# Second sum stage of a graph network: degree factors of all chunks from one-hot products

### What is the reference?

```python
for l in range(N_LAYERS):          # 3
    f1 = jax.nn.relu(x[row] @ nb_W[l] + nb_b[l])
    f2 = jax.nn.relu(x[col] @ self_W[l] + self_b[l])
    h = jax.nn.relu(jnp.concatenate([f1, f2], axis=1) @ att1_W[l] + att1_b[l])
    log_alpha = (h @ att2_W[l] + att2_b[l])[:, 0]
    mask = jnp.clip(jax.nn.sigmoid(log_alpha) * (ZETA - GAMMA) + GAMMA, 0.0, 1.0)
    rowsum = jax.ops.segment_sum(mask, row, num_segments=n) + 1e-06
    d_inv_sqrt = jnp.clip(rowsum ** (-0.5), 0.0, 10.0)
    vals = mask * d_inv_sqrt[row] * d_inv_sqrt[col]
    x = jax.ops.segment_sum(vals[:, None] * x[col], row, num_segments=n)
    out = out + x
```

### What was edited?

The list of looked-up chunks of the second sum stage becomes that of all 49 chunks, and the loop in which POOL fetched the factors of 19 chunks for that stage goes. The copy of the degree table to memory is written only in the first round.

```diff
-        LOOKUPS = [[c for c in range(NC1) if c not in BROUGHT], [c for c in range(NC1) if c not in BROUGHT], list(range(NC1))]
+        LOOKUPS = [[c for c in range(NC1) if c not in BROUGHT], list(range(NC1)), list(range(NC1))]
...
             for l in range(1, LAYERS):
-                if l == 2:
-                    g.wait_ge(signal("degrees_out"), 64)
-                    for i in range(len(BROUGHT)):
-                        bring_degrees(g, 1, i, top)
                 g.wait_ge(signal("table"), l)
...
                     sp.wait_ge(signal("r_val"), l + 1)
-                    for h in range(2):
+                    for h in range(0 if l else 2):
                         sp.dma_start(at(degree_d, 256 * h, [[512, COLS // 2], [1, 256]]), DEGR[h * (COLS // 2):(h + 1) * (COLS // 2)]).then_inc(signal("degrees_out"), 16)
```

### What does the profiler show before the change?

One profiled execution on the slowest core, in us unless ns is written; L12 is line 12 of the kernel. 1 busy time (PEld: TensorE's weight loads), 2 busy tenths in 40 slices (PEclk: granted clock), 3 DMA queues, 4 the chain that ended last, 5 costly groups with the idle time before them and its releaser, 6 DMA issues.

```text
span 3537.5 us, 33522 instructions
## 1 busy us (share of the span) xinstructions
PE 1671.9 (47%) x8938; PEld 1263.7 (36%) x8938; DVE 1980.5 (56%) x5467; ACT 1197.4 (34%) x2834; POOL 1878.2 (53%) x1863
## 2 busy tenths in 40 slices
PE   1146665662677724445444652126516311565553
PEld 0145554551455423333333431014405200353332
DVE  6757787888666534444443662128707411687554
ACT  0045554551344312222223651014518200354432
POOL 0076776767556566556565657740170677003665
PEclk9977778775788856666766775559858555797655
DMA  0034443440111131111211231013203200233442
GB/s 6 13 87 114 124 115 114 115 115 25 37 45 52 43 81 47 46 47 50 51 35 30 65 87 27 21 33 113 91 8 86 60 24 24 72 123 97 106 102 73
DMA packets 280383, 230.52 MB, mean 65 GB/s; under 512 B 158166, under 2 KB 210316, under 8 KB 280069
## 3 DMA queue, kind: packets, MB, share of 16 engines
q1 hardware_dynamic: 222725, 188.32, 18.8%
q0 software_dynamic: 57472, 40.06, 5.3%
HBM read 155.70 MB, written 84.44 MB: 68 GB/s over the span
## 4 chain that ended last, share of the span: by engine, by line
DVE 31%; another core or an unknown queue 27%; issue 13%; PE 10%; ACT 8%; DVEq 7%; DMA 2%; POOL 2%; SPq 1%; ACTq 1%
PE bank L1575 3%; DVE den L403 2%; DVE den L399 2%; DVE XC L587 2%; DVE dstat L391 2%; DVE regs L403 1%; DVE G L401 1%; DVE XC L577 1%; DVE G L386 1%; DVE den L1385 1%; DVE big L1719 1%; DVEq L385 1%; DVE stat L575 1%; ACT den L1479 1%
## 5 line engine op out<-in xcount | busy, mean ns | idle before, releaser
L1108 POOL DMA_INDIRECT big<-layer_rows,late x392 | 396.2, 1011 | 234.7 <-issue 118.7
L1115 POOL DMA_INDIRECT out<-G,scat_i x196 | 193.7, 988 | 318.8 <-DVE G L1414 260.5
L1999 POOL DMA_INDIRECT regs<-in_x,G x200 | 214.7, 1074 | 230.9 <-DVEq L1851 170.3
L1088 POOL DMA_INDIRECT G<-x_after_layer,own_i x196 | 199.0, 1015 | 190.2 <-DVE VS L1225 132.9
L1076 POOL DMA_INDIRECT late<-degree_factors,late x152 | 152.0, 1000 | 272.9 <-DMA degree_factors<-den 229.7
L2008 POOL DMA_INDIRECT regs<-in_x,G x200 | 220.8, 1104 | 136.8 <-DVE G L542 82.6
L682 POOL DMA_INDIRECT x_after_layer<-big,scat_i x200 | 196.9, 985 | 157.1 <-DVE big L851 101.1
L396 DVE RECIPROCAL bank<-dstat 128x8 f32<-128x8 f32 (+1 forms) x98 | 20.0, 204 | 431.7 <-issue 358.0
L1575 PE MATMUL bank<-regs,SQ 99*128 99x256 bf16 x1308 | 232.0, 349 | 58.5 <-issue 37.5
L1536 PE MATMUL bank<-big,regs 128*128 128x256 f32 x294 | 129.2, 531 | 261.7 <-issue 142.7
L1088 POOL DMA_INDIRECT G<-x_after_layer,far_i x196 | 198.1, 1011 | 62.6 <-issue 62.6
(11 more groups left out here) (425 smaller groups left out, 5305.4 us busy)
## 6 DMA issues: line engine op xcount, KB each, us to landing
den<-in_x SPq DMA_DIRECT2D x96, 256.0 KB
x_after_layer<-den SPq DMA_DIRECT2D x96, 256.0 KB
regs<-x_after_layer SPq DMA_DIRECT2D x96, 256.0 KB
out<-regs SPq DMA_DIRECT2D x96, 256.0 KB
XC<-row_of_far_degree SPq DMA_DIRECT2D x109, 128.0 KB
layer_rows<-TS SPq DMA_DIRECT2D x98, 128.0 KB
regs<-row_of_edge SPq DMA_DIRECT2D x83, 128.0 KB
regs<-sought SPq DMA_DIRECT2D x49, 196.0 KB
```

Of the source, the lines that this page charges most:

```text
L1088: g.indirect_dma_start(G[:, b, grp // 2, grp % 2, :], None, x1_d, bass.IndirectOffsetOnAxis(ap=ix[:, u:u + 1], axis=0), bounds_check=top, ...
L1108: ahead(g, l, REVERSED, lambda u, l=l: g.indirect_dma_start(far[:, tile_of(u // C, u % C), :], None, xt_d[l - 1], bass.IndirectOffsetOnAxi ...
L1115: g.indirect_dma_start(out, bass.IndirectOffsetOnAxis(ap=scat_i[1][:, u:u + 1], axis=0), SUM[b][:, k, :], None, bounds_check=top, oob_is_e ...
L1999: g.indirect_dma_start(GR[:, c % DEEP, k, 0, :], None, a["x"], bass.IndirectOffsetOnAxis(ap=own0[:, c * C + k:c * C + k + 1], axis=0), bou ...
```

### How fast was the old version?

| what | value |
|---|---|
| time of the kernel, median of 3 | 2740.86 us |
| the profiled execution: its span | 3537.5 us |
| DVE busy | 1980.5 us (56%) |
| POOL busy | 1878.2 us (53%) |
| PE busy | 1671.9 us (47%) |
| ACT busy | 1197.4 us (34%) |
| waits in the chain that ended last put down to "another core or an unknown queue" | 27% |

### Faster or slower?

New time over old: 1.0083, so slower.

The changed kernel takes 2766.01 us (median of 4 runs, 2760.57 to 2767.48) against 2742.19 us of the kernel before, measured beside it (4 runs, 2736.95 to 2749.91). The ratio is 1.0083, with a 95% interval of 1.0063 to 1.0104: the change costs 0.83%, about 24 us.

What follows compares the result with a forecast made beforehand. It took the second sum stage to set the end: 200 us against about 150 plus 8 gave about 40 us gain in the trace, 15 to 30 without the profile, hence 2717 us, range 2688 to 2754.

Steps and rivals of the forecast that it cites:

- The other engines almost stand still while POOL issues its fetches: Second sum stage: during POOL's 76 fetches, only some six of 49 chunks are through by 2660 us in the trace.
- DVE held up by POOL's descriptor work: Second sum stage: one of two offered readings of why DVE is busy for only 3.3 of 60 us.
- the late landing of the fetches: Second sum stage: the other reading of DVE's idle time, said to go with the change equally well.
- Without the profile POOL is probably quicker, at 1.0 us a fetch: Second sum stage: 1.0 us a fetch instead of 1.3 shrinks the hole by 23 us, leaving 15 to 30 us gain.
- 49 lookups take about 150 us and the start some 8: Changed second sum stage: length from about 3 us a lookup chunk on DVE or ACT, against 200 us before.
- the 95 us window: Second sum stage after POOL's fetches: some 43 chunks go by in 95 us, ACT busy for 85 and DVE for 78.
- Each of 19 lookups adds 1.65 us to DVE and 1.45 to ACT: Second sum stage: added work per new lookup, about 1.65 us on DVE, 1.45 on ACT, 12 products on PE.
- The stage lies on the path that sets the end: Second sum stage, some 200 us in the trace: everything behind it waits for its last stored row.
- The way to the other side: Second sum stage: hole only in the profiled execution, stage 135 us before, 155 after, about 2761 us; slower given chance 0.18.
- the 38 us hole: Second sum stage: gap in the trace between DVE's small product of chunk 4 at 2584.3 us and the next scan.

### Why was the prediction wrong?

**The main cause of the outcome.** In the second sum stage every looked-up chunk takes 2.62 us of DVE (four masked sums, a product, a scan), a fetched one 0.78; on ACT it is four scalings, a copy and two passes of 0.72 us, against the scalings and the copy. With 30 lookups and 19 fetched chunks the stage took 114.8 us, and in its middle 80 us ACT was busy for 76.0 and DVE for 66.7. With 49 lookups it takes 138.7 us, with ACT busy for 77.7 and DVE for 77.2 of 80. The 23.9 us between them are the loss, 2742 to 2766 us. What the change took away, POOL's 76 fetches of 1.3 us, ran beside the others and held nobody up. In the changed kernel DVE sets the pace: 49 x 2.62 us are 128 of the 138.7, and its instructions make 91% of the chain in those 80 us. It is not the only limit: with DVE's masked sums of the 19 chunks left out the kernel took 2767.4 us, with the chain mostly on ACT, and with ACT's passes left out too 2766.0, since the loop through PE's in-order queue of products and transposes then takes 2.61 us a chunk. Conversely, DVE's masked sums added to the kernel before brought it to 2770.6 us, ACT's passes to 2773.1 and PE's products to 2770.5, though at a lower clock of PE (0.73, 0.72 and 0.85 in the middle of the stage, against 0.98), so that for PE the full price stays open.

**"The other engines almost stand still while POOL issues its fetches": wrong, and the step that failed.** The expected gain was the end of this standstill. The prediction took a hole of some 90 us in the traced execution for a property of the kernel. That execution had a span of 3537.5 us; the kernel traced again had one of 2744.2 us, no hole, and a stage of 114.8 us instead of about 200. With the 76 fetches put back into the changed kernel, their values unused, its stage took 139.9 us against 138.7, so "DVE held up by POOL's descriptor work" does not hold; nor does "the late landing of the fetches", for which DVE waited 0.6 us in the second trace of the kernel before. The first sum stage, which the prediction took as the one without a hole, at about 150 us, was stretched in the first trace as well: in the second trace it lasts 122.7 us to the first gather behind it. What made the hole in the first trace was not found.

**"Without the profile POOL is probably quicker, at 1.0 us a fetch": wrong.** In the second trace of the kernel before, whose span of 2744.2 us is within 3 us of the timed medians, POOL still issues every 1.3 us (1.00 and 0.30). The 797 us of difference were no cost of profiling but of that execution, and the prediction discounted the hole by a share where it had to be struck out.

**"49 lookups take about 150 us and the start some 8": too long.** The stage takes 138.7 us. The price of 3 us a lookup chunk came from the same disturbed trace, where the 95 us window ran at a PE clock of 0.90; the steady pace at 1.00 is 2.62 us. It did not fit its own source either: 26 lookups at 3 us and 17 fetched chunks at 1.5 make 104 us, more than the 95 us of the window.

**"Each of 19 lookups adds 1.65 us to DVE and 1.45 to ACT": about right.** From the fetched 0.78 to 2.62 us is 1.84 on DVE, a little more than said. 19 x 1.84 = 35 us, of which the slack that DVE had before took about 11; on ACT 19 x 1.45 = 28 us, of which slack took about 4.

**"The stage lies on the path that sets the end": right.** The parts before and behind it changed by -5.3 and 1.2 us.

**The way to the other side was the true one.** The prediction's strongest rival said that the hole is of the profiled execution alone, and gave 2761 us; 2766 was measured. Its difference of 20 us stands beside 24, though both of its lengths, 135 and 155 us (158 by the prediction's own sum), were 16 to 20 us too long. A sign of it was readable in the page: a span 29% over the timed median, and 27% of the chain put down to a releaser that the profile could not name.

### What carries over to other kernels?

Set the span of a trace beside the timed runs before reading anything from it: where they lie far apart, a hole in it is no evidence until a second trace shows it again. Work on an engine with nothing else to do (here 99 us of POOL's fetches beside a stage of 115) is free as long as it ends in time; taking it off and giving it to engines that are 83 to 95% busy costs most of its price there (24 us, where DVE got 35 us of work and ACT 28). Where several engines run in step, leaving one engine's work out and seeing nothing come back does not clear it; add the work to the other kernel too, and read PE's clock in every such run.

### What did the runs show of the hardware that was not expected?

- The same program on the same kind of chip left spans of 3537.5 and 2744.2 us, with mean granted PE clocks of 0.712 and 0.783; what lengthened the first was not found. In the long one DVE and ACT resumed from the 38 us hole together, at 2622.50 and 2622.49 us.
- Taking products away from PE made the stage slower: with 11 of 12 products left out for 19 of 49 chunks PE's clock in the middle of the stage was 0.65 instead of 1.00, 12 products took 2.57 instead of 1.32 us, and the stage grew from 138.7 to 164.7 us.
- More products did not keep the clock up either: with 12 products added for each of the 19 fetched chunks it was 0.85 against 0.98 without them (348 and 264 products in the same 80 us).
